# A decoder block on one core: the keys' projection in its own PSUM area, an early signal from the first similarity, a stride-zero selector, and a new order of stages

**Trace summary.** How to read it: one execution, slowest core, us unless ns; L and a number is a source line. 1 busy time by engine, 2 the same in 40 slices (tenths; PEclk the granted TensorE clock), 3 DMA queues, 4 the chain that set the end, 5 groups by cost and what they waited for, 6 DMA issues and landing times. The chain is left out here.

```text
span 315.0 us, 5221 instructions
## 1 busy us (share of the span) xinstructions
PE 225.8 (72%) x1836; PEld 167.7 (53%) x1836; DVE 214.4 (68%) x667; ACT 97.4 (31%) x153; POOL 140.6 (45%) x182
## 2 busy tenths in 40 slices
PE   8598119809887897698766380349079999998991
PEld 3277017609766676476654260325036777764881
DVE  3128898999999999999995248382103554772497
ACT  1402741035252334625732531301001343435000
POOL 2485481074751032003467476777740466575000
PEclk9779857967999999989999578559859999999997
DMA  6500999506929999900169978970039999980996
GB/s 205 182 0 0 132 120 125 101 1 111 166 50 122 304 396 385 348 8 0 52 222 341 270 210 246 271 206 13 9 76 207 236 261 250 257 234 33 342 399 194
DMA packets 36890, 55.78 MB, mean 177 GB/s; under 512 B 6556, under 2 KB 26790, under 8 KB 36864
## 3 DMA queue, kind: packets, MB, share of 16 engines
q1 hardware_dynamic: 31680, 47.75, 59.4%
q10 hardware_dynamic: 768, 3.54, 5.2%
q0 software_dynamic: 4416, 4.15, 4.5%
HBM read 32.93 MB, written 25.17 MB: 184 GB/s over the span
## 5 line engine op out<-in xcount | busy, mean ns | idle before, releaser
L996 POOL DMA_INDIRECT slot_rows<-rows,arena x48 | 47.4, 987 | 20.3 <-issue 12.4
L1018 POOL DMA_INDIRECT expert_rows<-arena x28 | 27.9, 998 | 28.5 <-ACT arena L870 24.5
L805 ACT ACTIVATE arena<-unit 128x1024 f32<-128x1024 f32 x24 | 24.4, 1022 | 40.3 <-PE unit L496 40.2
L895 POOL TENSOR_SCALAR nmean<-mv 128x2 f32<-128x2 f32 x12 | 2.8, 234 | 72.5 <-DVE mv L1095 64.4
L1164 DVE TENSOR_REDUCE arena<-unit 128x4 f32<-128x1024 f32 (+1 forms) x24 | 29.1, 1214 | 2.1 <-PE unit L483 2.0
L496 PE MATMUL unit<-arena 128*128 128x256 bf16 (+1 forms) x128 | 30.4, 254 | 0.0
L1057 DVE MAX8 arena<-arena 128x8 f32<-128x256 f32 x80 | 30.0, 414 | 0.2
L1062 DVE MATCH_REPLACE8 arena<-arena 128x256 f32<-128x256 f32 x72 | 29.0, 410 | 0.0
L482 PE MATMUL unit<-arena 96*128 96x128 bf16 (+1 forms) x96 | 18.3, 275 | 13.6 <-DMA arena<-arena 13.1
L495 PE MATMUL unit<-arena,identb 128*128 128x128 bf16 x128 | 26.9, 228 | 0.0
L494 PE MATMUL unit<-arena 96*128 96x128 bf16 (+1 forms) x96 | 22.7, 255 | 1.3 <-ACT arena L805 0.9
(11 more groups left out here) (218 smaller groups left out, 575.5 us busy)
## 6 DMA issues: line engine op xcount, KB each, us to landing
ring<-in_w_gu SPq DMA_DIRECT2D x16, 384.0 KB, 8.8
expert_rows<-blank SPq DMA_DIRECT2D x8, 768.0 KB, 9.2
arena<-in_w_gu SPq DMA_DIRECT2D x16, 384.0 KB, 10.6
arena<-expert_rows SPq DMA_DIRECT2D x7, 768.0 KB, 9.1
slot_rows<-blank SPq DMA_DIRECT2D x1, 4608.0 KB, 19.3
arena<-slot_rows ACTq DMA_DIRECT2D x12, 288.0 KB, 9.7
arena<-ring_dn SPq DMA_DIRECT2D x24, 128.0 KB, 7.2
ring_dn<-in_w_dn SPq DMA_DIRECT2D x16, 192.0 KB, 10.4
```

Source lines behind the costliest of these rows:

```text
L805: act_fn(prob[:, n, :], unit_at((key, b)), ACT.Exp, scale=D ** -0.5).then_inc(unit_free((key, b)), 1)
L996: pool.indirect_dma_start(out=slot_dram, out_offset=bass.IndirectOffsetOnAxis(ap=place[:, t, k:k + 1], axis=0), in_=rows[:, t, :], in_offs ...
L1018: pool.indirect_dma_start(out=z_dram, out_offset=bass.IndirectOffsetOnAxis(ap=rowi[:, p:p + 1], axis=0), in_=yrow[:, p % NY, :], in_offset ...
```

**Old kernel.**

| | before |
|---|---|
| median of 3 runs (lowest to highest) | 318.94 us (318.6 to 319.54) |
| the profiled execution: time, span | 316.73 us, 315.0 us |
| busy: TensorE, VectorE, ScalarE, GpSimd | 225.8, 214.4, 97.4, 140.6 us |
| granted TensorE clock, mean of the span | 0.879 |
| first step of the filler on VectorE starts | 36.32 us |
| first matmul on expert rows (L638) starts | 238.17 us |

**Computes.**

```python
def attn(x, Wqkv, Wout):                       # B=4, S=256, E=256, H=16 heads of D=16
    q, k, v = split(x @ Wqkv.T)
    q, k = rope(q), rope(k)
    a = softmax(causal(q @ k.T * D ** -0.5))
    return heads_joined(a @ v) @ Wout.T

def xattn(h, adj_raw, Wq, Wk, gamma_raw):      # h = ctx_512: (4, 256, 64); adj_raw = layernorm(x)
    sim = sum_over_4_heads((h @ Wq.T) @ (h @ Wk.T).T) / (sqrt(16) * 4)      # (4, 256, 256)
    threshold = the 76th largest of each row of sim
    A = sigmoid(sim) * (sim >= threshold)
    A = (A + A.T) / 2
    g = sigmoid(gamma_raw)
    return (1 - g) * adj_raw + g * A

def ffn(h):                                    # 64 experts, 6 for each token, 48 slots for each expert
    topk_w, topk_ids = grouped_topk(sigmoid(h @ gate_w), bias)   # 4 of 8 groups, then 6 experts
    rows sorted into expert slots; y = down(silu(gate(rows)) * up(rows)); gathered, weighted, summed
    return y + shared_expert(h)

x = x + attn(layernorm(x)); x = x + xattn(ctx, layernorm(x)); x = x + ffn(layernorm(x))
```

**Change tried.** The keys' projection X1 goes to an area of `unit` instead of waiting for `proj`, and VectorE instead of ScalarE copies it to SBUF. The similarity X2 is cut in two steps, X20 and X21, of four tiles each; the first two tiles have a signal of their own (`sim_first`), ScalarE copies two tiles at a time, and the filler waits for its pair of tiles alone. The sigmoid of the similarity is a stage of its own, X3. The selector `sel`, 128 columns for each head, becomes one column for each head, and TensorE reads it with stride zero. GpSimd's constants are built at X0. The list of stages is replaced: X20 stands ahead of A1a1, and F, G and Z steps are other in number and place.

```diff
--- before.py
+++ after.py
@@ -59,24 +59,13 @@
 HPC = P // D
 
 STEPS = [(step[:-1] if step[0] not in "FGZ" else step[0], int(step[-1] if step[0] not in "FGZ" else step[1:])) for step in """
-    A1a0 X00 A1a1 X10 A1b0 A1c0 A2a0 A1d0 A1b1 A2b0 A2c0 A2d0 A1c1 X20 A2a1 A2b1 F2 A1a2 A2c1 F28 MT0 A2d1 U00 U10 A1d1
-    F3 U20 A1b2 F1 A1c2 F11 U30 U40 A1a3 A1d2 U50 A2a2 MS0 MT1 F13 A2b2 U01 A2c2 A1b3 A2d2 F12 U11 A1c3 A2a3 U21 F5 U31
...
+    A1a0 X00 X10 A1b0 X20 A1a1 F12 A1c0 A2a0 X21 A1b1 A2b0 F4 A1c1 A2c0 F8 X30 A2d0 MT0 A1a2 A2a1 F4 A1d0 F12 X31 A1b2
+    A2b1 A1a3 A1d1 F5 U00 U10 F4 A2c1 F2 U20 U30 A2d1 A1c2 A2a2 U40 R0 F4 A2b2 U50 F1 A2c2 A1d2 A1b3 MS0 F5 A2d2 F7 MT1
+    F11 A1c3 U01 D1a0 A2a3 U11 ME0 F3 U21 F7 U31 F1 D1a1 U41 F6 U51 F5 MS1 A2b3 A1d3 A2c3 ME1 F1 MT2 F5 D1b0 D1c0 U02 F7
+    D1d0 U12 A2d3 D1e0 U22 F5 U32 D20 U42 F1 D1a2 U52 F1 MS2 V0 F1 ME2 MT3 D1b1 F5 D1c1 D3a0 F6 D3b0 G9 U03 D1d1 G7 U13
+    F1 D1e1 G7 U23 G4 U33 D21 U43 Z2 F1 G5 Z1 G2 P0 U53 MS3 G5 D3a1 ME3 MT4 D1b2 F4 D3b1 Z3 D1c2 R1 G1 U04 F3 G13 Z1 D1d2
+    F1 Z3 U14 G2 U24 F3 D1e2 Z3 G16 U34 G5 F5 P1 U44 D22 U54 ME4 D1b3 G5 D1a3 Z1 D3a2 F1 D1c3 Z5 G5 D1d3 F2 Z4 F1 G2 D1e3
+    F1 Z2 F1 D3b2 G1 R2 Z1 G48 F1 D23 Z1 P2 Z5 D3a3 F1 D3b3 Z4 F1 R3 MS4 G1
 """.split()]
 
 S_UNITS = [("S", 0, 0), ("S", 0, 1), ("S", 1, 0), ("S", 1, 1), ("S", 1, 2), ("S", 1, 3)]
@@ -84,15 +73,13 @@
 
 AREAS = {"gen": [], "proj": [], "unit": [], "out": []}
 USES = {"A1b": ("gen", "xnT"), "A1d": ("gen", "v"), "D1a": ("gen", "aT"), "D1d": ("gen", "onT"), "D1e": ("gen", "att"),
-        "D3a": ("gen", "x3T"), "D3b": ("gen", "lg"), "X0": ("proj", "QT"), "X1": ("proj", "KT"), "A1c": ("proj", "qk"), "D1b": ("proj", "otok"),
+        "D3a": ("gen", "x3T"), "D3b": ("gen", "lg"), "X0": ("proj", "QT"), "X1": ("unit", "KT"), "X2": ("unit", "sim"), "A1c": ("proj", "qk"), "D1b": ("proj", "otok"),
         "P": ("gen", "pos")}
 NORMS = []
 for _st, _b in STEPS:
     if _st in USES:
         AREAS[USES[_st][0]].append((USES[_st][1], _b))
     NORMS += {"A1a": [("ln1", _b)], "D1e": [("ln2", _b)], "D2": [("ln3", _b)]}.get(_st, [])
-    if _st == "X2":
-        AREAS["unit"] += [("sim", 0), ("sim", 1)]
     if _st == "MT" and _b >= 1:
         AREAS["gen"] += [("mT", _b - 1)]
         AREAS["out"] += [(0, _b - 1), (1, _b - 1)]
@@ -189,7 +176,7 @@
         work = cut(AT, 2, S)
         wo = cut(AT, 2, E)
         masks, masksT = cut(AT, P, dt=BF16), cut(AT, P, dt=BF16)
-        sel = cut(AT, H, P, dt=BF16)
+        sel = cut(AT, H, dt=BF16)
         late = ring[:, RA - 6:].rearrange("p r e c g f -> p (r e c g f)")[:, 0:H * S].bitcast(BF16).rearrange("p (a h s) -> p a h s", a=2, h=H)
         qst = [cut(AT, H, S, dt=BF16), qst1, late[:, 0]]
         kst = [cut(AT, H, S, dt=BF16), kst1, late[:, 1]]
@@ -286,7 +273,7 @@
         var_ready, norm_ready, spread_ready = sem("var_ready"), sem("norm_ready"), sem("spread_ready")
         xn_ready, shuffled, sin_done, roped, part0, rest_ready, part1, part2 = (
             sem(n) for n in ("xn_ready", "shuffled", "sin_done", "roped", "part0", "rest_ready", "part1", "part2"))
-        shift_ready, sim_ready, adj_row = (sem(n) for n in ("shift_ready", "sim_ready", "adj_row"))
+        shift_ready, sim_first, sim_ready, adj_row = (sem(n) for n in ("shift_ready", "sim_first", "sim_ready", "adj_row"))
         x3_ready = sem("x3_ready")
         sel_ready, place_ready = sem("sel_ready"), sem("place_ready")
         sh_act = sem("sh_act")
@@ -429,22 +416,27 @@
                     pe.wait_ge(free[area], n)
 
             def context_projection(m):
-                claim("proj", ("QT", 0) if m == 0 else ("KT", 0))
+                area, name, to = (("proj", ("QT", 0), proj), ("unit", ("KT", 0), unit_at(("KT", 0))))[m]
+                claim(area, name)
                 if m == 0:
                     pe.wait_ge(pads_ready, 1)
                     pe.wait_ge(ctx_in, 32)
                 for n in range(2):
-                    last = mm(proj[:, n * 512:(n + 1) * 512], wx[:, m, :], ctxs[:, n * 512:(n + 1) * 512], start=True, stop=True)
-                last.then_inc(full["proj"], 1)
-
-            def similarity():
-                emptied(pe, "proj", ("KT", 0))
-                for u in range(2):
-                    for j in range(4):
-                        t = 4 * u + j
-                        b = t // TPB
-                        last = mm(unit[:, u, j * S:(j + 1) * S], cq[:, t * P:(t + 1) * P], ck[:, b * S:(b + 1) * S], start=True, stop=True)
-                    last.then_inc(full["unit"], 1)
+                    last = mm(to[:, n * 512:(n + 1) * 512], wx[:, m, :], ctxs[:, n * 512:(n + 1) * 512], start=True, stop=True)
+                last.then_inc(full[area], 1)
+
+            def similarity(u):
+                emptied(pe, "proj", ("QT", 0))
+                emptied(pe, "unit", ("KT", 0))
+                claim("unit", ("sim", u))
+                to = unit_at(("sim", u))
+                for j in range(4):
+                    t = 4 * u + j
+                    b = t // TPB
+                    last = mm(to[:, j * S:(j + 1) * S], cq[:, t * P:(t + 1) * P], ck[:, b * S:(b + 1) * S], start=True, stop=True)
+                    if t == TPB - 1:
+                        last.then_inc(sim_first, 1)
+                last.then_inc(full["unit"], 1)
 
             def transpose_norm(b):
                 claim("gen", ("xnT", b))
@@ -493,7 +485,7 @@
                     area = unit_at((key, b))[:, j * w:(j + 1) * w]
                     mm(area, kst[b % 3][0:KT, h, kt * P:(kt + 1) * P], qst[b % 3][0:KT, h, kt * P:S], start=True, stop=False)
                     mm(area[:, 0:P], identb[:, :], masksT, start=False, stop=False)
-                    last = mm(area, sel[:, h, :], nmT[:, kt * P:S], start=False, stop=True)
+                    last = mm(area, sel[:, h:h + 1].broadcast_to((P, P)), nmT[:, kt * P:S], start=False, stop=True)
                 last.then_inc(full["unit"], 1)
 
             def pv(b, hg):
@@ -672,7 +664,7 @@
                                   down_weights(p)[0:FF, e, :], start=True, stop=True, tile_position=(0, CP * e))
                 last.then_inc(y_full, 1)
 
-            run = {"X0": lambda b: context_projection(0), "X1": lambda b: context_projection(1), "X2": lambda b: similarity(),
+            run = {"X0": lambda b: context_projection(0), "X1": lambda b: context_projection(1), "X2": similarity,
                    "A1b": transpose_norm, "A1c": project_qk, "A1d": project_v, "MT": shifts_turned, "ME": last_outputs,
                    "D1a": adjacency_turned, "D1b": heads_by_token, "D1d": heads_by_dim, "D1e": project_out,
                    "D3a": transpose_x3, "D3b": router, "P": positions, **{f"U{n}": units(n) for n in range(6)}}
@@ -723,18 +715,26 @@
                 ins.then_inc(act_step, 1)
                 sc.wait_ge(act_step, steps[0])
 
-            def copy_ctx(name, dst):
-                filled(sc, "proj", (name, 0))
-                nc.scalar.copy(dst, proj[:, :]).then_inc(free["proj"], 1)
-
-            def similarity():
-                sc.wait_ge(gamma_in, 16)
-                act_fn(gam[:, 1:2], gam[:, 0:1], ACT.Sigmoid).then_inc(gamma_sig, 1)
-                for u in range(2):
-                    filled(sc, "unit", ("sim", u))
-                    nc.scalar.copy(simS[:, 4 * u:4 * u + 4, :].rearrange("p t s -> p (t s)"), unit[:, u, :]).then_inc(sim_ready, 1)
-                    act_fn(adj[:, 4 * u:4 * u + 4, :].rearrange("p t s -> p (t s)"), unit[:, u, :], ACT.Sigmoid,
-                           scale=1.0 / (HC * (DC // HC) ** 0.5)).then_inc(free["unit"][u], 1)
+            def copy_queries():
+                filled(sc, "proj", ("QT", 0))
+                nc.scalar.copy(cq, proj[:, :]).then_inc(free["proj"], 1)
+
+            def similarity(u):
+                of = unit_at(("sim", u))
+                for h in range(2):
+                    if u == 0 and h == 0:
+                        sc.wait_ge(sim_first, 1)
+                    else:
+                        filled(sc, "unit", ("sim", u))
+                    t = 4 * u + TPB * h
+                    nc.scalar.copy(simS[:, t:t + TPB, :].rearrange("p t s -> p (t s)"), of[:, TPB * S * h:TPB * S * (h + 1)]).then_inc(sim_ready, 1)
+
+            def gates(u):
+                if u == 0:
+                    sc.wait_ge(gamma_in, 16)
+                    act_fn(gam[:, 1:2], gam[:, 0:1], ACT.Sigmoid).then_inc(gamma_sig, 1)
+                act_fn(adj[:, 4 * u:4 * u + 4, :].rearrange("p t s -> p (t s)"), unit_at(("sim", u)), ACT.Sigmoid,
+                       scale=1.0 / (HC * (DC // HC) ** 0.5)).then_inc(unit_free(("sim", u)), 1)
 
             def spread(dst, src, kind, b):
 
@@ -832,7 +832,7 @@
                 filled(sc, "unit", ("sg", n))
                 act_fn(ssh[0:FF, n * 512:(n + 1) * 512], unit_at(("sg", n))[0:FF, 0:512], ACT.Silu).then_inc(sh_act, 1)
 
```

(18 more changed lines are left out.)

**Predicted.** VectorE was taken to bound the kernel until about 170 us, GpSimd's chain of placements to set the end afterwards. The sum was 318.9 - 9 (VectorE's work brought forward) - 1 = 309 us, range 302 to 316 us.

**After the run.** New time over old: 0.9233, so faster.

The kernel after takes 294.62 us (median of 10 runs) beside 318.77 us before on the same chips: ratio 0.9233, 95% interval 0.918 to 0.9287. The profiled execution has a span of 292.1 us (before 315.0 us), a mean granted clock of 0.901 (before 0.879), and busy times of 220.9 us for TensorE, 208.2 for VectorE, 96.2 for ScalarE and 134.4 for GpSimd.

A forecast was written before the change was run, and what follows sets the result against it.

The forecast's parts named there:

- the early similarity brings 9 us: VectorE's 9.7 us wait for the first Q/K projection: filler starts near 13.5 us, about 9 us of work comes forward.
- the rest of the new order is worth about 1 us: Behind the backlog: last heads ahead of the third router may give back some 2 us; new waits may cost as much.
- the placements would only move: GpSimd's chain of placements, 198.73 to 230.69 us, sets the end and should move forward with VectorE.
- the selector's build is off the chain: Selector's build: claimed to be off the chain, with no size given.
- new in-order waits might eat the gain: New list's in-order engines: waits eat the 9 us and 4 more, ending at 323 us; slower by over 0.3%: 0.08.

**Why the prediction had the right chain and less than half of the gain.**

The main cause of the 24 us: the end hangs on one chain, VectorE's work as far as the first routing (the choice of experts for the first pair of token tiles) and then GpSimd's 48 placements (the indirect DMAs that put token rows into the experts' slots), and the new list shortens both. The first placement starts at 133.17 us instead of 152.06, and the 48 take 73.70 us instead of 79.60; reading the rows back and the expert stage give 1.9 us back, and the sum is the 22.9 us between the profiled spans. The new parts alone, in the old order, are worth nothing: 319.44 us against 318.45.

- **That the early similarity brings 9 us: right in size, not shown alone.** The prediction let the filler (VectorE's search for the 76th largest) start near 13.5 us and reckoned 9 us of VectorE's work brought forward. It starts at 12.46 us, and with the new parts and only the front of the new list (as far as the sigmoid of the similarity) the kernel took 309.56 us, ratio 0.9707, 9.3 us less; the interval of the ratio allows 6.7 to 12.0 us, and the traced first placement comes 7.0 us earlier. That run has the narrow selector too, whose share in it no run separates, and a wait of 7.5 us where its filler steps were taken away.
- **That the rest of the new order is worth about 1 us: the term that was mis-sized.** The prediction gave it "some 2 us", less what new waits cost. Measured, by splicing the old list onto the new one, it is about 15 us: 0.9707 falls to 0.9534 with the new order kept to the end of the first routing (5.5 us), and to 0.9233 with all of it (9.6 us). Where the one share ends and the other begins depends on where the list is cut. The prediction had looked for idle time of VectorE in one late row, its wait of 6.3 us for the last sequence's turned adjacency, and held the length of everything else fixed. That wait did fall, to 2.5 us, but the gain lay elsewhere.
- **That VectorE's instructions keep their length: wrong, though never said.** The prediction had no term for it. Up to the first routing VectorE is busy 6.25 us less for nearly the same work. Two casts of 32 columns took 1.51 and 2.20 us in the kernel before: each ran into an operation of GpSimd and ended 0.03 and 0.04 us after it. In the new kernel, between GpSimd's operations, the same two take 0.16 and 0.18 us. The Trainium skill, page "SBUF — State Buffer", section "SBUF: two separate sides", says that VectorE and GpSimd share a pair of SBUF ports under "an exclusive lock, not a bandwidth split", and that the loser stands still until the other's whole instruction is done; the trace agrees, with those two ends. The trace of the kernel before had it to be read: a mean of 687 ns for a cast of 32 columns whose median is 181 ns.
- **That the placements would only move: wrong.** The prediction saw their chain from 198.73 us on, which is the 24th of the 48; the longer pauses lie up to there. GpSimd issues one placement in 1.28 us, and 48 of them with four norms in between set the end as long as the next routing is ready when the last is placed. In the kernel before it was not: the second routing ended at 176.86 us, 5.9 us after the last row of the first had been placed (170.96 us), since three of its steps stood in VectorE's list behind a mixing that waited 4.28 us for a norm. That norm's input was there at 166.36 us, but GpSimd began it at 171.03 us, behind the placements in its own program. In the new kernel the second routing ends at 147.67 us and the twelfth placement at 152.45 us, so GpSimd goes on at 152.76 us. This hand-over is worth 2.5 of the 5.9 us; 2.7 us come from shorter waits of the third and ninth placement for score units on TensorE. That this order counts was tried: with the old order from the end of the first routing on, the first placement at 134.51 us, the 48 took 82.9 us and the kernel 303.24 us. There 7.78 us pass between the twelfth and the thirteenth placement, as in the kernel before, and the ninth waits 4.81 us, behind the third sequence's output projection on TensorE, which took 3.75 us instead of 1.97 at a granted clock of 0.52.
- **That the selector's build is off the chain: wrong in the new kernel.** With the wide selector put back the ratio to the kernel before is 0.9452 instead of 0.9233, some 7 us, and in the trace the first placement comes 6.9 us later. GpSimd's three selects take 7.10 us in front of the second sequence's norm, which ScalarE then does at 24.97 us instead of 16.69.
- **That new in-order waits might eat the gain: they did, but in the old order.** Exchanging two neighbours of the old list so that the casts no longer met GpSimd brought the first placement 2.4 us forward and the time not at all (319.55 us): TensorE was granted 0.50 of its clock for the third sequence's output projection, which took 3.75 us instead of 1.97, and the ninth placement waited 2.7 us longer behind it. The same befell the new parts in the old order, whose first placement came 3.1 us earlier (3.75 us, 319.44 us). What lowered the clock is not shown: TensorE was busy 2.53 of the 4.70 us just ahead, but 2.54 of 4.70 us in the kernel before, where the clock stayed at 1.00. In the new kernel TensorE is busy 9.42 of 10 us around the same projection, 132 to 142 us, at a granted clock of 1.00.

Left open, beside the clock: how the 5.5 us that the new order brings between its front and the end of the first routing divide between the shorter splits of the maxima (4.9 us in the traces) and VectorE's wait for the first score units (7.5 us with the new front alone, 2.8 us in the new kernel). The run with the new order kept through the first two sequences' score units, 305.32 us, scattered too widely to tell.

**What to carry to other kernels.**

Where several in-order engines walk one list, follow the chain across engines and ask of each hand-over which of the two is late; three steps that stood a few places behind a wait cost some 2.5 us here, and that shows as idle time of the next engine, not of their own. Compare an instruction's mean with its median before taking its length as fixed: a long one next to a short one of the same shape points to another engine. And an improvement tried alone may show nothing, as two did here (the new parts in the old order 1.0019, the casts 1.006), because what follows can take the gain back: in both, the ninth placement waited longer behind a projection at the lower clock.

**What the runs showed of the hardware.**

- Some VectorE operations from SBUF to SBUF stood still while GpSimd worked on SBUF: 1.51 and 2.20 us instead of 0.18 us for casts, 2.08 and 2.90 us instead of 1.22 us for float32 products and sums of 1024 columns. Match-replaces of 256 columns (0.41 us) and operations that read PSUM (1.21 us) kept their length beside such operations of GpSimd. GpSimd seems to lose too: of its three equal selects the third, which began 0.93 us before a held-up operation of VectorE ended, took 2.80 us, the others 2.01 and 2.00 us.
- A gain on VectorE can go where TensorE's clock falls: with the casts mended the eight matmuls of a projection ran at a granted 0.50 in place of 1.00, 3.75 us instead of 1.97. TensorE had been busy 2.53 of 4.70 us just ahead; it had been no busier (2.54 of 4.70 us) in the kernel before, where the clock stayed at 1.00, so these runs do not show what lowers it.
- An indirect DMA of 128 rows behind another costs GpSimd mostly 0.97 or 0.98 us and 0.30 us of issue, in all traces here; behind other work it takes up to 1.24 us.
